# First head stores only the even bias tiles; the second head rebuilds the odd ones, by column halves

## The edit

The first head still makes all 16 tiles, but stores only the even ones; the tile of an odd row is left in its slot for that row and then overwritten. The second head makes the odd tiles again, from `adj` loaded a second time, and stores them; it loads the even ones. From the third head on all tiles are loaded, as before. The mask and the addition work on 1024 columns at a time, with a semaphore count for each half; the low half of the mask comes right after p_lo, before the high half of the bias, and the high half of the mask after it.

```diff
             def store_bias(t, k):
-                sp.wait_ge(bias_made, t + 1)
+                sp.wait_ge(bias_made, 2 * t + 2)
...
+            def next_adj(made, c):
+                sp.wait_ge(bias_made, 2 * made)
+                own_wait(sp)
+                load_adj(c, 1)
...
             with sp.Fori(0, NT // 2 - 2) as c:
-                store_bias(2 * c + 1, 1)
-                load_adj(c + 1, 1)
+                next_adj(2 * c + 2, c + 1)
                 transpose_probs(2 * c, 0)
                 store_bias(2 * c + 2, 0)
                 load_adj(c + 2, 0)
                 transpose_probs(2 * c + 1, 1)
...
-            store_bias(NT - 1, 1)
-            for k in range(2):
-                sp.wait_ge(bias_stored[k], 8 * NT)
-            for k in range(2):
-                load_bias(NT - 2 + k, k, k)
+            next_adj(NT, 0)
+            sp.wait_ge(bias_stored[0], 8 * NT)
+            load_bias(NT - 2, 0, 0)
+            for k in range(2):
                 transpose_probs(NT - 2 + k, k)
+            def rebuilding_head():
+                def store_rebuilt(c):
+                    sp.wait_ge(bias_made, 2 * c + (2 * NT + 2))
+                    own_wait(sp)
+                    sp.dma_start(bias_dram[2 * c + 1], bias[:, 1]).then_inc(bias_stored[1], 16)
+                with sp.Fori(0, NT // 2 - 1) as c:
+                    store_rebuilt(c)
+                    load_adj(c + 1, 1)
+                    load_bias(2 * c + NT, 2 * c + 2, 0)
+                    for k in range(2):
+                        transpose_probs(2 * c + (NT + k), k)
...
             with pool.Fori(0, NT // 2) as c:
                 for k in range(2):
-                    pool.wait_ge(mask_made, 2 * c + k + 1)
-                    nc.gpsimd.tensor_tensor(by_position(bias[:, k]), by_position(bias[:, k]),
-                                            by_column(adj_raw[:, k]), ALU.add).then_inc(bias_made, 1)
+                    for half in range(2):
+                        pool.wait_ge(mask_made, 4 * c + (2 * k + half + 1))
+                        cols = position_half(bias[:, k], half)
+                        nc.gpsimd.tensor_tensor(cols, cols, column_half(adj_raw[:, k], half), ALU.add).then_inc(bias_made, 1)
+            power(slice(0, 2), 6)
+            with pool.Fori(0, NT // 2) as c:
+                for half in range(2):
+                    pool.wait_ge(mask_made, 2 * c + (2 * NT + half + 1))
+                    cols = position_half(bias[:, 1], half)
+                    nc.gpsimd.tensor_tensor(cols, cols, column_half(adj_raw[:, 1], half), ALU.add).then_inc(bias_made, 1)
...
-                def bias_row(i, par, between=None):
-                    bias_half(0, par, 2 * ub + 2 * i, bias_there(i, par))
+                def bias_row(i, par, masks, between=None):
+                    bias_half(0, par, 2 * ub + 2 * i, bias_there(i, par, 0))
                     if between:
                         between()
-                    bias_half(1, par, 2 * ub + 2 * i, None)
+                    masked(i, par, 0, masks)
+                    bias_half(1, par, 2 * ub + 2 * i, bias_there(i, par, 1))
+                    masked(i, par, 1, masks)
+                def masked(i, par, half, masks):
+                    if masks:
+                        mask(i + 2, par, half, True)
+                    if again and par == 1 and not (isinstance(i, int) and i == NT - 1):
+                        mask_again(half_of(i) + 1, half, True)
...
-                bias_row(0, 0)
-                if first:
-                    mask(2, 0, True)
-                bias_row(1, 1)
+                bias_row(0, 0, first)
+                bias_row(1, 1, first)
                 split_probs(0, ub, not first)
-                if first:
-                    mask(3, 1, True)
...
                 step(NT - 1, 1)
+                if first:
+                    for half in range(2):
+                        mask_again(0, half, False)
```

More of the change, by code:

```diff
@@ L286, in by_column, with position_half, column_half @@
             return tile.rearrange("p (r c) -> p c r", c=C)
+        def position_half(tile, half):
+            return by_position(tile)[:, half * (C // 2):(half + 1) * (C // 2)]
+        def column_half(tile, half):
+            return by_column(tile)[:, half * (C // 2):(half + 1) * (C // 2)]
         block = ctx.enter_context(nc.Block())
@@ L351, in _ @@
                 transpose_probs(2 * c + 1, 1)
-            store_bias(NT - 3, 1)
-            load_adj(NT // 2 - 1, 1)
+            next_adj(NT - 2, NT // 2 - 1)
             transpose_probs(NT - 4, 0)
@@ L356, in _ @@
             transpose_probs(NT - 3, 1)
-            store_bias(NT - 1, 1)
+            next_adj(NT, 0)
+            sp.wait_ge(bias_stored[0], 8 * NT)
+            load_bias(NT - 2, 0, 0)
             for k in range(2):
-                sp.wait_ge(bias_stored[k], 8 * NT)
-            for k in range(2):
-                load_bias(NT - 2 + k, k, k)
                 transpose_probs(NT - 2 + k, k)
+            def rebuilding_head():
[9 more added lines that the diff above has]
+                        transpose_probs(2 * c + (NT + k), k)
+                store_rebuilt(NT // 2 - 1)
+                load_bias(2 * NT - 2, 0, 0)
+                transpose_probs(2 * NT - 2, 0)
+                sp.wait_ge(bias_stored[1], 8 * NT)
+                load_bias(2 * NT - 1, 1, 1)
+                transpose_probs(2 * NT - 1, 1)
             def head(h, last):
@@ L372, in head @@
                     transpose_probs(NT * h + (NT - 2 + k), k)
-            with sp.Fori(1, H - 1) as h:
+            sp.wait_ge(x_normed, 4)
+            load_rows(2)
+            rebuilding_head()
+            with sp.Fori(2, H - 1) as h:
                 sp.wait_ge(x_normed, 2 * h + 2)
@@ L427, in _ @@
                 for k in range(2):
-                    pool.wait_ge(mask_made, 2 * c + k + 1)
-                    nc.gpsimd.tensor_tensor(by_position(bias[:, k]), by_position(bias[:, k]),
-                                            by_column(adj_raw[:, k]), ALU.add).then_inc(bias_made, 1)
-            with pool.Fori(1, H) as h:
+                    for half in range(2):
[8 more added lines that the diff above has]
+                    nc.gpsimd.tensor_tensor(cols, cols, column_half(adj_raw[:, 1], half), ALU.add).then_inc(bias_made, 1)
+            with pool.Fori(2, H) as h:
                 power(slice(0, 2), 6 * h)
@@ L880, in bias_half @@
                 dve.wait_ge(scores_ready, unit2 + half + 1)
-                if half == 0:
+                if loaded:
                     dve.wait_ge(*loaded)
-                else:
+                if half == 1:
                     dve.wait_ge(logits_ready, unit2 + 1 + SCORE_BANKS_FREE)
@@ L919, in add_rows, with mask @@
                                                ALU.mult, ALU.add).then_inc(rows_added, 1)
[L921 to L926, removed]
-                                        ALU.is_equal, ALU.mult).then_inc(mask_made, 1)
-            def head(h, first, last):
+            def mask(t, par, half, stored):
+                if half == 0:
+                    dve.wait_ge(adj_loaded[par], 8 * (t - par) + 16)
+                    if stored and par == 0:
+                        dve.wait_ge(bias_stored[par], 8 * (t - par))
+                    if stored:
+                        dve.wait_ge(logits_ready, 2 * t + (SCORE_BANKS_FREE - 3))
+                nc.vector.tensor_scalar(position_half(bias[:, par], half), column_half(adj_raw[:, par], half), 0.0, MASKED,
+                                        ALU.is_equal, ALU.mult).then_inc(mask_made, 1)
@@ new lines, in mask_again @@
+            def mask_again(c, half, stored):
+                if half == 0:
+                    dve.wait_ge(adj_loaded[1], 16 * c + (16 + 8 * NT))
+                    if stored:
+                        dve.wait_ge(bias_stored[1], 16 * c)
+                        dve.wait_ge(logits_ready, 4 * c + (2 * NT + SCORE_BANKS_FREE - 1))
+                nc.vector.tensor_scalar(position_half(bias[:, 1], half), column_half(adj_raw[:, 1], half), 0.0, MASKED,
+                                        ALU.is_equal, ALU.mult).then_inc(mask_made, 1)
@@ L932, in head, with bias_there, half_of @@
+            def head(h, first, last, again=False):
                 ub = h * NT
-                def bias_there(t, par):
+                def bias_there(t, par, half):
                     if first:
-                        return bias_made, t + 1
-                    return bias_loaded[par], h * (8 * NT) + 8 * t + (16 - 8 * par - 8 * NT)
+                        return bias_made, 2 * t + (half + 1)
+                    if again and par == 1:
+                        return bias_made, 2 * half_of(t) + (2 * NT + half + 1)
+                    return None if half else (bias_loaded[par], h * (8 * NT) + 8 * t + (16 - 8 * par - 8 * NT - 8 * NT * par))
+                def half_of(t):
+                    return t // 2 if isinstance(t, int) else pair_of[0]
```

(31 more changed lines are left out.)

## What the kernel has to compute

```python
x = x + _L0_gnn_ref(_layernorm(x), adj, adj, Wq, Wk, Wv, Wout)
x = x + _L0_ffn_ref(_layernorm(x)[None], gate_w, gate_b, w1, b1, w2, b2)[0]

def _L0_gnn_ref(x, spatial_encoding, edge_encoding, Wq, Wk, Wv, Wout):
    q = (x @ Wq).reshape(h, n, d)
    k = (x @ Wk).reshape(h, n, d)
    v = (x @ Wv).reshape(h, n, d)
    a = jnp.einsum('hnd,hmd->hnm', q, k) * scale
    a = a + spatial_encoding + edge_encoding
    mask = spatial_encoding == 0.0
    a = jnp.where(mask, -1000000.0, a)
    a = jax.nn.softmax(a, axis=-1)
    a = jnp.where(mask, 0.0, a)
    out = jnp.einsum('hnm,hmd->hnd', a, v)
    out = out.transpose(1, 0, 2).reshape(n, h * d)
    return out @ Wout
```

## The kernel as it stood

| what | value |
|---|---|
| time of the kernel | 1909.3 us |
| profiled execution, its span | 1909.06 us, 1906.5 us |
| TensorE (PE) busy | 1862.5 us, 98% of the span |
| VectorE (DVE) busy | 1139.0 us, 60% |
| GpSimd (POOL) busy | 131.7 us, 7% |
| L926 mask on VectorE, 16 times | 2035 ns median |
| L429 addition on GpSimd, 16 times | 5542 ns median |
| L902 p_lo on VectorE, 128 times | 2285 ns shortest, 2289 median, 6308 longest |
| 64.6 to 226 us (first head's rows): PE, DVE busy of 161.4 us | 150.9 us, 151.2 us |
| 299 to 461 us (second head's rows): PE, DVE busy of 162 us | 162.0 us, 91.5 us |
| 60 to 240 us: PE's scores waiting for the logits (DVE max_b) | 7.5 us, 13 times |
| 60 to 240 us: PE waiting for pT_hi, x_norm, pT_lo | 2.9, 2.5 and 2.1 us |

### Profiler output for the unedited kernel

One profiled execution on the slowest core, in us unless ns is written; L12 is line 12 of the kernel. 1 busy time (PEld: TensorE's weight loads), 2 busy tenths in 40 slices (PEclk: granted clock), 3 DMA queues, 4 the chain that ended last, 5 costly groups with the idle time before them and its releaser, 6 DMA issues.

```text
span 1906.5 us, 38359 instructions
## 1 busy us (share of the span) xinstructions
PE 1862.5 (98%) x13521; PEld 1324.5 (69%) x13521; DVE 1139.0 (60%) x1846; ACT 743.9 (39%) x758; POOL 131.7 (7%) x80
## 2 busy tenths in 40 slices
PE   7899899999999999999999999999999999997999
PEld 6566586668766786668666776678666876674666
DVE  7999846555554645555554555554554557677444
ACT  5433434343434334343434344343434343334222
POOL 1454300000000000000000000000000001113000
PEclk9999999999999999999999999999999999998999
DMA  6899926985298809983498719881798539862000
GB/s 211 252 290 280 248 58 157 228 191 134 66 231 207 206 0 214 214 193 89 116 225 207 161 33 229 210 194 44 171 214 206 113 80 227 209 145 89 12 11 23
DMA packets 569764, 304.54 MB, mean 160 GB/s; under 512 B 535924, under 2 KB 548230, under 8 KB 551302
## 3 DMA queue, kind: packets, MB, share of 16 engines
q1 hardware_dynamic: 569734, 304.15, 65.6%
HBM read 151.01 MB, written 18.87 MB: 89 GB/s over the span
## 4 chain that ended last, share of the span: by engine, by line
PE 85%; issue 5%; DVE 4%; ACT 1%; DMA 1%; DVEq 0%; SPq 0%; POOL 0%; ACTq 0%; POOLq 0%
PE psum L496 18%; PE psum L498 18%; PE psum L497 18%; PE psum L557 10%; PE psum L562 10%; PE psum L558 10%; DVE logits L886 1%; ACT logits L715 1%; DVE p_lo L902 1%; DVE p_lo L1082 0%; DMA pT_hi<-p_hi 0%; DVE p_hi L1080 0%; DMA bias_tiles<-bias 0%; PE psum L505 0%; DVE q_mem L869 0%
## 5 line engine op out<-in xcount | busy, mean ns | idle before, releaser
L713 ACT ACTIVATE p_hi<-logits,negmax 128x2048 f16<-128x2048 f32 x128 | 256.3, 2002 | 734.5 <-DVE negmax L892 734.5
L557 PE MATMUL psum<-vo,pT_hi 128*128 128x256 f16 x2048 | 455.7, 273 | 3.3 <-DMA pT_hi<-p_hi 2.9
L558 PE MATMUL psum<-vo,pT_hi 128*128 128x256 f16 x2048 | 455.7, 273 | 0.0
L496 PE MATMUL psum<-k_mem,q_mem 128*128 128x512 f16 x1024 | 388.2, 379 | 8.5 <-DVE max_b L886 7.5
L497 PE MATMUL psum<-k_mem,q_mem 128*128 128x512 f16 x1024 | 388.1, 379 | 0.0
L498 PE MATMUL psum<-k_mem,q_mem 128*128 128x512 f16 x1024 | 388.1, 379 | 0.0
L886 DVE CUSTOM_DVE_ANT_0 logits<-psum,bias 128x1024 f32<-128x1024 f32 x128 | 156.7, 1224 | 376.9 <-PE psum L498 368.9
L902 DVE TENSOR_TENSOR p_lo<-logits,p_hi 128x2048 f16<-128x2048 f32 x128 | 336.9, 2632 | 28.9 <-ACT logits L715 27.5
L715 ACT ACTIVATE logits<-logits,negmax 128x2048 f32<-128x2048 f32 x128 | 254.4, 1987 | 0.0
L562 PE MATMUL psum<-vo,pT_lo 128*128 128x256 f16 x2048 | 244.5, 273 | 2.2 <-DMA pT_lo<-p_lo 2.1
L557 PEld LDWEIGHTS psum<-vo,pT_hi 128*128 128x128 f16 x2048 | 200.7, 98 | 42.6 <-issue 9.4
(11 more groups left out here) (114 smaller groups left out, 1864.2 us busy)
## 6 DMA issues: line engine op xcount, KB each, us to landing
bias<-bias_tiles SPq DMA_DIRECT2D x112, 1024.0 KB, 6.2
adj_raw<-in_adj SPq DMA_DIRECT2D x16, 1024.0 KB, 7.7
bias_tiles<-bias SPq DMA_DIRECT2D x16, 1024.0 KB, 5.9
x_raw<-in_x SPq DMA_DIRECT2D x8, 256.0 KB, 3.0
rows<-in_x SPq DMA_DIRECT2D x2, 1024.0 KB, 7.8
pT_hi<-p_hi SPq DMA_TRANSPOSE x128, 6.3
pT_lo<-p_lo SPq DMA_TRANSPOSE x128, 4.3
logits<-in_L_ffn_w SPq DMA_DIRECT2D x8, 256.0 KB, 3.3
```

The costliest lines, as they stand in the source:

```text
L496: nc.tensor.matmul(o, a_hi, b_hi, start=first, stop=False)
L557: nc.tensor.matmul(o, pT_hi[:, par, t], vo[:, t, 0], start=(t == 0), stop=False)
L558: nc.tensor.matmul(o, pT_hi[:, par, t], vo[:, t, 1], start=False, stop=False)
L713: nc.scalar.activation(p_hi[:, par], logits[:, par], ACT.Exp, bias=negmax[:, par:par + 1], scale=1.0).then_inc(p_hi_ready, 1)
```

## On the chip

The edit hardly moved the run time (-0.28%).

The kernel after takes 1903.7 us (median of 15 executions, 1901.29 to 1905.77), the one before, beside it, 1909.1 us: a ratio of 0.9972 with a 95% interval of 0.9965 to 0.9979, so 5.4 us or 0.28% faster. The profiled execution took 1903.27 us, its span 1901.5 us.

What follows compares the result with a forecast made beforehand. TensorE was taken to bound all later heads, with the first head losing 19.4 us as p_lo waits GpSimd's addition out. About 9 us back in rows, 5 at the seam, 4 given back: 10 us, so 1899.5 us, between 1891 and 1906.

Steps and rivals of the forecast that it cites:

- 9 us back in the first head's rows: First head's 15 rows of scores: about 9 us of the 19.4 us lost against the second head come back.
- the seam: Between first and second head: last odd store leaves the queue ahead of bias load and transposes; 3 to 5 us, 5 summed.
- This step of the prediction: First head's rows: VectorE's p_lo waits GpSimd's addition out; the addition starts some 2.5 us earlier, leaving p_lo mostly free.
- the late tile in the third row: First head, third row: half mask needs a tile landing 7.7 us after issue; logits late, as the tile did already.
- the row's chain: A row's half mask about 1 us, addition 5.6, p_lo 2.2: about 9 us, under the second head's 9.8 us average.
- The second head's loss: Second head's start: odd-row masks and additions delay first p_lo some 4 us; TensorE waits 3 to 5 us, 4 summed.
- The rival that would have made it slower: Half mask and high half wait for tiles every row; nothing gained, 0.4 us more in 30 rows: 1921 us; slower 0.09.

## Looking back

### Why the prediction was right in its direction and its gain nearly twice too large

The forecast was 1899.5 us, 9.8 us faster; measured were 1903.7 us, 5.4 us faster, inside the range that was given. Its sum was 9 us back in the first head's rows, 5 at the seam of the two heads and 4 given back in the second head; the profiles show 5.8, 3.0 and 4.4.

**Main cause of the gain: p_lo no longer waits a whole addition out.** In the first head VectorE's p_lo and GpSimd's addition of the bias did not run together: the one that started later waited. Before, p_lo took 5.4 us in the median there, 2.3 us where no addition ran; with the mask and the addition done by column halves it takes 3.1 us, because the first half of the addition now starts as the high half of the logits does instead of 2.4 us behind its end. With the halves alone, all 16 tiles stored as before, the kernel took 1903.7 us, as with the whole change; with the odd tiles' stores moved to the second head and no halves it took 1911.4 us, slower than the kernel before, and p_lo still took 5.5 us. From the fourth row on, the first head's rows went from 132.9 to 124.7 us, the pace that TensorE sets in the later heads (125.0 us). This step of the prediction was right. The Trainium skill, SBUF — State Buffer, "Who interferes with whom", states that a VectorE instruction with two SBUF inputs contends with a GpSimd instruction that reads SBUF, and that the order of issue decides which of the two blocks. The trace agrees: p_lo ends 2.15 us after the addition before the change and after it, and one addition that began 0.16 us behind a p_lo took 4.84 us instead of 2.86.

**Seen, but priced at nothing: the late tile in the third row.** The prediction named it and took it for a loss that the kernel before already had; its sum has no term for it. Before, the tile came late only behind the third maximum; what held the logits there was a p_lo that waited an addition out. Timeline of the kernel before, VectorE:

```profile
81.78 6.31 DVE L902 TENSOR_TENSOR p_lo<-logits,p_hi 128x2048 f16<-128x2048 f32 x1
88.01 1.27 DVE L886 CUSTOM_DVE_ANT_0 logits<-psum,bias,max_a 128x1024 f32<-128x1024 f32 x1
...
89.32 0.15 DVE L892 TENSOR_SCALAR negmax<-max_b 128x1 f32<-128x1 f32 x1
...
90.55 2.04 DVE L926 TENSOR_SCALAR bias<-adj_raw 128x2048 f32<-128x2048 f32 x1 [1.07 <-DMA adj_raw<-in_adj]
```

From the fourth row on some 7.9 us were to be had (132.9 against the 125.0 of a later head), so 9 us wanted a gain in the first rows too. The first head's rows gave back 5.8 us: 8.3 us from the fourth row on, less 2.5 us lost up to it. The half mask now stands ahead of the high half of the logits, and the tile that it needs had been issued behind the first p_lo's transpose: the half mask waited 5.9 us for it, TensorE then 4.2 us for the logits, and the matmuls after that ran at the lower clock for about 3.5 us. With that load, and the store in front of it, issued ahead of the transpose, and nothing else changed, the kernel took 1896.9 us, 6.8 us less; the first four maxima spanned 30.5 instead of 35.6 us, so about 5 us of the 6.8 are shown to be the load's. A smaller loss lies in the second row and stays in that kernel: its maximum comes 7.6 us after the first instead of 5.2, as a half mask beside an addition (2.65 us instead of 1.08) now stands in front of its high half of the logits, and TensorE waits 1.1 us for them.

**A detail of the row's chain that was missed.** The time that a row takes on VectorE and GpSimd was reckoned as half a mask, one addition of 5.6 us and p_lo. The high half of the mask is held by the first addition too, 2.60 us instead of 1.08, so that the second addition starts 1.05 us after the first ended, and p_lo still waits 0.9 us. The row stayed just short enough for TensorE to set the pace.

**Mis-sized: the seam.** Taking the last odd store out of the queue was put at 3 to 5 us, with 5 in the sum. It brought 3.0 us: 64.9 to 61.9 us, and the same with the change of the stores alone (61.9), while with the halves alone the seam stayed at 64.9. TensorE's wait for pT_hi there went from 2.5 to 0.9 us, and the granted clock, which before was 0.67 of full speed in the four microseconds from 238 us on, behind that wait, now stays at 1.00.

**The second head's loss was right in size, and only partly in cause.** Forecast were 3 to 5 us (4 in the sum) from masks and additions that make the first p_lo 4 us late. The head lost 4.4 us in its rows, 3.9 us up to the third head's first maximum (213.1 against 209.2 us). The first p_lo was 2.1 us later after the first maximum, half of what was forecast, and TensorE waited 2.1 us for its transpose. The rest of the 3.9 us is 1.7 us that TensorE was busy longer with as many matmuls: its granted clock was 0.88 from 302 to 306 us and 0.70 from 306 to 310, where it was 1.00 before. This term was not in the forecast. With the masks put behind that p_lo the wait was gone and the clock stayed at 1.00, but the head took 212.7 us and the kernel 1902.7, not to be told from 1903.7: the tile that the fourth row's mask needs, again issued behind the transposes, was waited for 2.9 us, and TensorE waited 0.7 and 0.5 us there and 0.9 us behind the sixteenth row. With no masks in the second head it took 209.7 us. How much of the loss is that tile alone was not run and stays open.

**The rival that would have made it slower did not come.** Half masks that wait for tiles in every row were feared. They waited 6 times in each of the two heads, 1.7 us at most in the second. Only in the third row did such a wait hold TensorE up: from the fourth row on the first head's rows ran at its pace, and in the second head its one wait was for a transpose.

**What the rebuilding is worth.** The whole change and the halves alone both took 1903.7 us in the median, of executions that spread from 1901.3 to 1905.8 and from 1900.3 to 1906.7 us. In the two profiles fewer stores bring 3.0 us at the seam and 3.7 in the first head's rows, and the second head gives 3.4 back; but the profiled execution of the halves alone took 2.3 us more than their median. So whether the rebuilding brings anything is not shown: it is 3.3 us in the two profiles and none in the medians. The stores were not what bound the first head.

### What to carry to other kernels

Where a VectorE instruction with two SBUF inputs is slow in one stage only, compare its end with the end of the GpSimd instruction beside it: a constant distance points to a wait, and what helped here was when the GpSimd work starts, not how much of it there is. When work is moved ahead of something on the critical path, its inputs move with it: look up where in the in-order queue their loads stand, above all in the first rows, where no earlier iteration has issued them ahead. A transfer that is deferred to a later stage has to be paid for there, and its price is read from the whole of that stage, up to where the next one starts: here its first rows lost 6.2 us, the stage 3.9.

### What the runs showed of the hardware that was not expected

The half mask, a VectorE instruction with one SBUF input, is held by GpSimd's addition as well: 2.60 us beside it, 1.08 us alone, ending 0.97 us after the addition's end. Which of the two waits is a matter of which starts first: the addition that met a running p_lo took 4.84 us, and the p_lo its usual 2.28 (timeline of the kernel after, VectorE and GpSimd):

```profile
78.01 2.28 DVE L942 TENSOR_TENSOR p_lo<-logits,p_hi 128x2048 f16<-128x2048 f32 x1
```

```profile
78.17 4.84 POOL L463 TENSOR_TENSOR bias<-bias,adj_raw 128x1024 f32<-128x1024 f32 x1 [1.04 <-DVE bias L969]
```

The short instructions and those that read the score banks in PSUM (`bias_half`, 1.27 us) took their usual time beside an addition.

A wait of TensorE of 4.2 us cost more than itself: eight score matmuls behind it came 0.43 us apart instead of 0.22, some 1.6 us more, with the granted clock at 0.57 from 93 to 97 us. Not every wait was followed by that: in the kernel with the tile loaded early TensorE waited 2.2 us at the start of the second head, and the clock stayed at 1.00.
